# A tridiagonalisation with its rank-two update written as D u' + u X', guard and scale on ScalarE, and a root of its own square sum below 64 rows

**Profiler page.** The page is one execution under the profiler, slowest core; times in us unless marked ns, Lnnn a source line. Parts: engine busy times, 40 slices in busy tenths (PEclk is TensorE's granted clock), DMA queues, the critical chain, the costliest instruction groups (busy, mean ns, idle before and its releaser), DMA issues.

```text
span 597.8 us, 10763 instructions; the slowest of 8 cores (596.0 to 597.8 us)
## 1 busy us (share of the span) xinstructions
PE 413.8 (69%) x2334; PEld 321.8 (54%) x2334; DVE 543.4 (91%) x3657; ACT 305.3 (51%) x943; POOL 219.8 (37%) x707
## 2 busy tenths in 40 slices
PE   5888887777766655443178574562069999999994
PEld 4766666555444333222167473451046888888872
DVE  6999999999999999998997998999977998989884
ACT  4444444445444445445387571122013687778874
POOL 5444444444444444434334330001001154554433
PEclk9999999999999999999995576555558999999997
DMA  5910000000000000000000000000000001110113
GB/s 86 214 43 1 2 1 2 1 1 2 1 2 1 2 2 2 1 2 1 0 2 1 3 2 0 1 2 1 1 0 2 0 2 35 33 34 18 35 33 83
DMA packets 7104, 9.69 MB, mean 16 GB/s; under 512 B 2317, under 2 KB 2949, under 8 KB 7039
## 3 DMA queue, kind: packets, MB, share of 16 engines
q1 hardware_dynamic: 7039, 9.01, 6.7%
HBM read 5.07 MB, written 3.93 MB: 15 GB/s over the span
## 4 chain that ended last, share of the span: by engine, by line
DVE 46%; PE 33%; POOL 7%; ACT 7%; issue 5%; DMA 0%; POOLq 0%; DVEq 0%
DVE inv_pivots L581 8%; DVE Qt L585 6%; PE bank L1347 5%; PE bank L1391 4%; PE bank L1352 3%; PE bank L1354 3%; DVE reflect_cols L507 3%; PE bank L1353 3%; DVE refl L409 3%; POOL mcol L1084 3%; PE bank L1372 3%; DVE reflect_cols L409 2%; PE bank L1587 2%; ACT mrow_outer L1170 2%; POOL refl L1091 2%
## 5 line engine op out<-in xcount | busy, mean ns | idle before, releaser
L1182 ACT ACTIVATE refl<-refl,scale_back 118x1 f32<-118x1 f32 (+58 forms) x118 | 34.7, 294 | 97.4 <-DVE scale_back L503 97.4
L1084 POOL TENSOR_SCALAR mcol<-refl 118x1 f32<-118x1 f32 (+58 forms) x118 | 33.4, 283 | 84.3 <-DVE refl L513 81.4
L1372 PE MATMUL bank<-ident,mcol 118*118 118x118 f32 (+58 forms) x118 | 38.5, 326 | 36.6 <-POOL mcol L1084 34.8
L581 DVE RECIPROCAL inv_pivots<-Qt 120x14 f32<-120x14 f32 x354 | 60.9, 214 | 0.3
L1391 PE MATMUL bank<-ident,refl 119*119 119x119 f32 (+58 forms) x118 | 38.9, 330 | 32.1 <-POOL refl L1091 32.1
L1087 POOL TENSOR_TENSOR A<-A,urow_outer 118x118 f32<-118x118 f32 (+58 forms) x118 | 36.9, 313 | 50.0 <-ACT urow_outer L1166 50.0
L1347 PE MATMUL bank<-refl,reflect_cols 119*119 119x2 f32 (+58 forms) x236 | 42.8, 250 | 12.0 <-DVE reflect_cols L409 8.3
L1347 PEld LDWEIGHTS bank<-refl,reflect_cols 119*119 119x119 f32 (+58 forms) x236 | 32.6, 192 | 33.1 <-DVE reflect_cols L409 33.1
L585 DVE TENSOR_TENSOR Qt<-Dl,inv_pivots 120x14 f32<-120x14 f32 x354 | 49.1, 174 | 0.0
L1347 PE MATMUL bank<-refl 119*119 119x6 f32 (+58 forms) x236 | 41.8, 248 | 5.8 <-DVE refl L409 3.6
L1372 PEld LDWEIGHTS bank<-ident,mcol 118*118 118x118 f32 (+58 forms) x118 | 17.4, 147 | 46.6 <-POOL mcol L1084 46.0
(11 more groups left out here) (423 smaller groups left out, 1491.2 us busy)
## 6 DMA issues: line engine op xcount, KB each, us to landing
x_all<-in_x_dram SPq DMA_DIRECT2D x4, 960.0 KB, 19.8
out_dram<-o SPq DMA_DIRECT2D x16, 240.0 KB, 2.4
w_s<-in_L_gnn_W_dram SPq DMA_DIRECT2D x2, 256.0 KB
b_s<-in_L_gnn_b_dram SPq DMA_DIRECT2D x1, 240.0 KB
wo_s<-in_L_gnn_wo_w_dram SPq DMA_DIRECT2D x1, 60.0 KB
gwb<-in_L_gnn_g_w_dram SPq DMA_DIRECT2D x1, 60.0 KB
phb<-in_L_gnn_ph_w_dram SPq DMA_DIRECT2D x1, 60.0 KB
thb<-in_L_gnn_th_w_dram SPq DMA_DIRECT2D x1, 60.0 KB
```

Of the source, the lines that this page charges most:

```text
L581: step(dve.reciprocal(inv_pivots[:, s, :], Qt[:, i - 1, s, :]))
L1084: pool.tensor_scalar(mcol[0:n, :], refl[0:n, GAP_COL, n - 1:n], -0.5, refl[0:n, D_COL, n - 1:n], ALU.mult, ALU.subtract).then_inc(nm_ready, 1)
L1182: act.activation(refl[0:r, U_BESIDE, r - 1:r], refl[0:r, U_HAT, r - 1:r], ACT.Copy, scale=scale_back[0:r, k + 1:k + 2]).then_inc(beside_re ...
L1372: te.transpose(bank[7][0:n, 0:n], mcol[0:n, :].broadcast_to([n, n]), ident[0:n, 0:n]).then_inc(mrow_done, 1)
```

**Timings so far.**

- median of 3 runs: 599.47 us (599.28 to 600.11)
- profiled execution, time: 599.48 us
- profiled execution, span of its slowest core (core 4): 597.8 us
- busy share: PE / DVE / ACT / POOL: 69% / 91% / 51% / 37%
- granted TensorE clock, 15 to 300 us: 1.00 of full speed
- transposes of the passed-on column at 100 and 99 rows begin: 60.10 and 62.66 us, 2.56 us apart
- dots at 30 and 29 rows begin: 221.24 and 223.35 us, 2.11 us apart

**Task.**

```python
h = relu(layernorm(x))                       # x: 128 x 120 x 512
# first layer, on h and adj (120 x 120)
degv = A.sum(axis=0) + A.sum(axis=1) - diagonal(A)
dinv = degv ** (-0.5)
Ln = dinv[:, None] * (diag(degv) - A) * dinv[None, :]
_, U = eigh(Ln)
agg = einsum('vn,bvd->bnd', U, features)
out = relu(agg @ W1 + b1) @ W2 + b2
...                                          # attention with pooled keys, softmax, 1x1 convolutions, batch norm
z = w_y + out
x = x + einsum('nv,bvd->bnd', U, z) + z
# second layer: a layer norm, relu and a sparse mix of rows, added to x
```

**Change tried.** Before, half of the term with the diagonal's gap is put into both outer products: GpSimd forms a shared column `mcol` from GAP_COL and D_COL, and both outer products use it. After, the update is D u' + u X': VectorE writes the column change D and X = u * gap + D, and no column is formed on GpSimd; signs are turned so that GpSimd adds. The guard (delta minus the scaled product) and `scale_back` go from VectorE to ScalarE. From 84 rows on, VectorE scales the product ahead of the half sums and takes D ahead of the gap. Under 64 rows TensorE forms the square sum in a product of its own, ahead of the dots; ScalarE takes the root of that, and VectorE the reciprocal of the root.

```diff
+    OWN_SQUARES = 64
+    OWN_FROM = N - OWN_SQUARES
+    WIDE = 84
...
@@ VectorE, in reflect(k, n)
-                dve.wait_ge(dots_done, k + 1)
-                dve.reciprocal(inv_s, s_).then_inc(inv_s_ready, 1)
-                if k:
-                    dve.wait_ge(beside_ready, k)
-                step(dve.tensor_scalar(sign, pairs[:, 0:1], 0.0, 0.5, ALU.is_ge, ALU.subtract))
...
-                step(ttr(scratch[0:n, 0:4], refl[0:n, GAP_COL:U_HAT + 1, n - 1], dots, change))
-                dve.wait_ge(dve_steps, signed)
-                step(dve.tensor_tensor(signed_half_s, s_, sign, op=ALU.mult))
...
-                dve.wait_ge(root_ready, k + 1)
-                step(dve.reciprocal(root, inv_root))
-                dve.wait_ge(dve_steps, scaled)
-                step(stt(pre, inv_root.broadcast_to([n, 2]), signed_half_s, pairs, ALU.mult, ALU.add))
...
-                dve.wait_ge(z_done, k + 1)
-                stt(vcol, zcol, change, inv_root, ALU.add, ALU.mult).then_inc(v_ready, 1)
-                dve.wait_ge(dve_steps, half_sum)
-                step(stt(u1_norm[0:n, k, :], root.broadcast_to([n, 2]), sign, pre, ALU.mult, ALU.add))
...
-                dve.wait_ge(v_ready, k + 1)
-                step(dve.tensor_tensor(guard[0:r], deltaI[0:r, r - 1:r], vcol[0:r], op=ALU.subtract))
...
+                def take_change():
+                    if k:
+                        dve.wait_ge(x_ready, k)
+                    step(ttr(scratch[0:n, 0:3], refl[0:n, X_COL:U_HAT + 1, n - 1], dots, change))
+                    return here()
+
+                def scale_product():
+                    stt(vcol, zcol, change, inv_root, ALU.add, ALU.mult).then_inc(v_ready, 1)
+
+                if n >= OWN_SQUARES:
+                    dve.wait_ge(dots_done, k + 1)
+                    dve.reciprocal(inv_s, s_).then_inc(inv_s_ready, 1)
+                    if k:
+                        dve.wait_ge(beside_ready, k)
+                    signed = take_sign()
+                    changed = take_change()
+                    dve.wait_ge(dve_steps, signed)
+                    step(dve.tensor_tensor(signed_half_s, s_, sign, op=ALU.mult))
+                    scaled = here()
+                    dve.wait_ge(z_done, k + 1)
+                    dve.wait_ge(root_ready, k + 1)
+                    step(dve.reciprocal(root, inv_root))
+                    if n >= WIDE:
+                        dve.wait_ge(dve_steps, changed)
+                        scale_product()
+                    dve.wait_ge(dve_steps, scaled)
+                    step(stt(half_sums, inv_root.broadcast_to([n, 2]), signed_half_s, pairs, ALU.mult, ALU.add))
+                    half_summed = here()
+                    if n < WIDE:
+                        scale_product()
+                    dve.wait_ge(dve_steps, half_summed)
+                    step(stt(u1_norm[0:n, k, :], root.broadcast_to([n, 2]), sign, half_sums, ALU.mult, ALU.add))
+                    divisors = here()
+                else:
+                    if k:
+                        dve.wait_ge(beside_ready, k)
+                    dve.wait_ge(dots_done, k + 1)
+                    signed = take_sign()
+                    changed = take_change()
+                    dve.wait_ge(root_ready, k + 1)
+                    step(dve.reciprocal(inv_root, root))
+                    inverted = here()
+                    dve.wait_ge(dve_steps, signed)
+                    step(stt(half_sums, root.broadcast_to([n, 2]), sign, pairs, ALU.mult, ALU.add))
+                    dve.wait_ge(z_done, k + 1)
+                    step(dve.tensor_tensor(signed_half_s, s_, sign, op=ALU.mult))
+                    scaled = here()
+                    dve.wait_ge(dve_steps, inverted)
+                    scale_product()
+                    dve.wait_ge(dve_steps, scaled)
+                    step(stt(u1_norm[0:n, k, :], inv_root.broadcast_to([n, 2]), signed_half_s, half_sums, ALU.mult, ALU.add))
+                    divisors = here()
+                    dve.reciprocal(inv_s, s_).then_inc(inv_s_ready, 1)
...
-                dve.tensor_tensor(scale_back[0:n, k + 1:k + 2], inv_norm, root, op=ALU.mult).then_inc(scale_ready, 1)
-
-                dve.wait_ge(old_diagonal_done, k + 1)
-                dve.wait_ge(dve_steps, measured)
-                step(dve.tensor_scalar(gap_[0:r], Db[0:r, k + 1:k + 2], old_diagonal, -1.0, ALU.add, ALU.mult))
...
-                step(stt(refl[0:r, D_COL, r - 1:r], refl[0:r, COLUMN_A, r - 1:r], scale_back[0:r, k + 1:k + 2],
-                         refl[0:r, A_COLUMN, r - 1:r], ALU.mult, ALU.add))
-                dve.wait_ge(dve_steps, halved)
-                step(dve.tensor_tensor(refl[0:r, GAP_COL, r - 1:r], refl[0:r, U_HAT, r - 1:r], gap_[0:r], op=ALU.mult))
+                def take_gap():
+                    dve.wait_ge(old_diagonal_done, k + 1)
+                    dve.wait_ge(dve_steps, measured)
+                    step(dve.tensor_tensor(gap_[0:r], old_diagonal, Db[0:r, k + 1:k + 2], op=ALU.subtract))
+
+                def take_column_change():
+                    dve.wait_ge(scale_ready, k + 1)
+                    dve.wait_ge(acol_ready, k + 1)
+                    dve.wait_ge(a_ready, k + 2)
+                    stt(refl[0:r, D_COL, r - 1:r], refl[0:r, COLUMN_A, r - 1:r], scale_back[0:r, k + 1:k + 2],
+                        refl[0:r, A_COLUMN, r - 1:r], ALU.mult, ALU.add).then_inc(d_ready, 1)
+
+                if n >= WIDE:
+                    take_column_change()
+                    take_gap()
+                    dve.wait_ge(dve_steps, here())
+                else:
+                    take_gap()
+                    take_column_change()
+                    dve.wait_ge(d_ready, k + 1)
+                stt(refl[0:r, X_COL, r - 1:r], refl[0:r, U_HAT, r - 1:r], gap_[0:r], refl[0:r, D_COL, r - 1:r],
+                    ALU.mult, ALU.add).then_inc(x_ready, 1)
@@ GpSimd
-                    pool.tensor_scalar(mcol[0:n, :], refl[0:n, GAP_COL, n - 1:n], -0.5, refl[0:n, D_COL, n - 1:n],
-                                       ALU.mult, ALU.subtract).then_inc(nm_ready, 1)
@@ ScalarE
-                act.activation(urow_outer[0:n, 0:n], bank[6][0:n, 0:n], ACT.Copy, scale=mcol[0:n, :]).then_inc(urow_outer_ready, 1)
+                act.wait_ge(d_ready, k)
+                act.activation(urow_outer[0:n, 0:n], bank[6][0:n, 0:n], ACT.Copy, scale=refl[0:n, D_COL, n - 1:n]).then_inc(urow_outer_ready, 1)
...
+                else:
+                    act.wait_ge(square_sum_done, k - OWN_FROM + 1)
+                    act.activation(reflect_cols[0:n, ROOT:ROOT + 1], bank[4][0:n, 0:1], ACT.Sqrt).then_inc(root_ready, 1)
                 if k:
                     urow_product(k, n)
                     mrow_product(k, n)
+                act.wait_ge(v_ready, k + 1)
+                act.activation(bank[5][0:r, 0:1], reflect_cols[0:r, V_COL:V_COL + 1], ACT.Identity, bias=deltaI[0:r, r - 1:r],
+                               scale=-1.0).then_inc(guard_ready, 1)
+                act.wait_ge(inv_u1_ready, k + 1)
+                act.activation(scale_back[0:n, k + 1:k + 2], reflect_cols[0:n, INV_NORM:INV_NORM + 1], ACT.Copy,
+                               scale=reflect_cols[0:n, ROOT:ROOT + 1]).then_inc(scale_ready, 1)
@@ TensorE
-                te.transpose(bank[7][0:n, 0:n], mcol[0:n, :].broadcast_to([n, n]), ident[0:n, 0:n]).then_inc(mrow_done, 1)
+                te.wait_ge(x_ready, k)
+                te.transpose(bank[7][0:n, 0:n], refl[0:n, X_COL, n - 1:n].broadcast_to([n, n]), ident[0:n, 0:n]).then_inc(mrow_done, 1)
...
+                if n < OWN_SQUARES:
+                    mm(bank[4][0:n, 0:1], refl[0:n, COLUMN_A, n - 1:n].broadcast_to([n, n]), refl[0:n, COLUMN_A, n - 1:n]).then_inc(square_sum_done, 1)
+                mm(bank[1][0:n, 0:5], refl[0:n, COLUMN_A, n - 1:n].broadcast_to([n, n]), refl[0:n, U_HAT:ZERO + 1, n - 1]).then_inc(dots_done, 1)
```

More of the change, by code:

```diff
@@ L57, in spectral_attention_mix @@
      FIRST_SIGN, FIRST_HEAVIER, HEAVIER_SIGN, SIGN, COLUMNS) = range(23)
-    (HALF_SIGN, INV_S, SIGNED_HALF_S, INV_ROOT, ROOT, INV_U1, INV_NORM, V_COL, V_GUARDED, SHARE, GAP, CHANGE) = range(12)
-    GAP_COL, D_COL, U_BESIDE, U_HAT, U_AGAIN, COLUMN_A, A_COLUMN, UNIT, ZERO = range(9)
+    HALF_SIGN, SIGNED_HALF_S, INV_S, ROOT, INV_ROOT, INV_U1, INV_NORM, V_COL, SHARE, GAP, CHANGE = range(11)
+    X_COL, U_BESIDE, U_HAT, COLUMN_A, A_COLUMN, UNIT, ZERO, D_COL = range(8)
     ctx = ExitStack()
@@ L150, in spectral_attention_mix @@
         mrow_outer = sb("mrow_outer", [N, N])
-        refl = sb("refl", [N, 9, N])
+        refl = sb("refl", [N, D_COL + 1, N])
         scale_back = sb("scale_back", [N, STEPS + 1])
@@ L246, in spectral_attention_mix @@
         a_ready = sem("a_ready")
-        nm_ready = sem("nm_ready")
+        d_ready = sem("d_ready")
+        x_ready = sem("x_ready")
+        guard_ready = sem("guard_ready")
+        square_sum_done = sem("square_sum_done")
```

(60 more changed lines are left out.)

18 lines of the change are left out of this document (4 added, 14 removed).

**After the run.** New time over old: 1.0078, so slower.

The changed kernel takes 604.7 us (603.97 to 604.72; a fourth execution, 620.07 us with the cores of one die at a lower granted clock, is left out); its time over that of the kernel before is 1.0078 (95% interval 1.0063 to 1.0092): slower by 0.8%, outside the range forecast. The profiled execution took 603.97 us, with a span of 602.2 us on its slowest core (core 1); the granted TensorE clock was 1.00 from 10 to 280 us in both kernels, so the clock has no part in this.

A forecast was written before the change was run, and what follows sets the result against it. The prediction took one serial loop over engines, 118 steps long, to bound the kernel. Gains of 3.4 us and 5.6 us, together 9 us, took 599.5 to 590.5 us; it predicted 590 us, range 579 to 600 us.

The forecast's parts named there:

- 3.4 us at 64 rows and more: First outer product starts as the root ends, not after the shared column: 0.06 us a step over 56 steps.
- 5.6 us under 64 rows: Root skips the first reciprocal (0.19 us), VectorE gains one small operation (0.10 us): 0.09 us a step over 62 steps.
- the loop that was named: At 64 rows and more: root, first term, GpSimd's subtraction, next column, TensorE's transposes, next root; nearly as long, gaining 0.06 us.
- the branch over GpSimd: At 98 rows, through the second rank-one term: deleting GpSimd's shared column makes it about 0.35 us shorter.
- the term for the waits: Order of waits in VectorE's program: the prediction gave it no term, so nothing was counted.
- The other side that the prediction named: Added product delays dots 0.11 us, guard holds next column 0.05 us: about +13 us, less 5.6, 606 us; slower 0.13.

**Why the prediction was wrong.**

The forecast was 590 us, faster by 9 us: 3.4 us at 64 rows and more, because the first outer product could start at once after the root, and 5.6 us under 64 rows, because the root no longer waits for a reciprocal. Measured: 604.7 us, slower by 5.2 us. In the traces the steps from 119 to 64 rows took 3.0 us more, and those from 64 rows down 1.4 us more.

**The main cause.** The change puts VectorE's wait for the matrix product ahead of the reciprocal of the root, directly before the wait for the root. With that one wait moved back behind the reciprocal, and all else of the change kept, the kernel took 598.2 us, 6.5 us less and below the 599.5 us of before; the same line moved forward in the kernel before made it 605.9 us, 6.1 us more. The product has ended ahead of the root in either place, by 0.04 us at 119 rows and by 0.41 us at 11 rows in the kernel before with the line moved, and the delay is the same at both. What is added is an instruction: with two waits ahead of the reciprocal, the one for the root becomes an EVENT_SEMAPHORE of its own in VectorE's queue (21 ns, 56 times in the changed kernel, 118 times in the kernel before with the line moved, and not once at this place in the kernel before or with the wait moved back). The reciprocal starts 0.10 us after the root instead of 0.03. In the changed kernel, where VectorE's own operations set the step, each step of 64 rows and more is 0.05 us longer by it, 2.8 us directly. The other 3.0 us, in the stretch from 100 to 84 rows, come from what the delay lines up: GpSimd's updates follow the root by way of ScalarE and are not delayed by the reciprocal, while VectorE's operations are. VectorE's one-element product for the reflector column then starts together with GpSimd's update of A and takes as long as the update (0.39 us instead of 0.16, 14 steps of 16). With the delay away it starts 0.04 us before the update and takes 0.16 us.

**At 64 rows and more: the branch got shorter as claimed, but the loop that was named is not what mainly holds the step, and a term was left out.** The claim was that the branch over GpSimd gets much shorter while the step does not, since a second loop (root, first outer product, GpSimd's work on A, next column) is nearly as long, and that a step would gain 0.06 us. GpSimd's first update does come earlier, 0.58 us after the root's start at 97 rows instead of 0.69 at 98. But from 12 to 150 us GpSimd has 0.5 us of the changed kernel's chain of waits and VectorE 107 us; before it was 35 and 23. With the wait moved back GpSimd has 11 us and VectorE 84. So the step is held mainly by VectorE's own operations, one after the other. With the wait moved back, the steps from 119 to 64 rows took 134.9 us against 137.9 before: 2.9 us less, where 3.4 were forecast. That the sum comes near is in part luck: it was 0.12 us a step from 119 to 100 rows, less than 0.01 from 100 to 84 and 0.03 from 84 to 64, and not 0.06 in each. What failed is the term for the waits, put at nothing: I read the diff of VectorE's program for operations and not for the order of its waits, and took every operation's duration as fixed while one engine's instructions moved against the other's. The collision could be foreseen in kind: in the kernel before, the guard (two SBUF inputs) had just that stretch beside GpSimd's first update, as these rows of its timeline at 99 rows show:

```profile
61.81 0.42 POOL L1087 TENSOR_TENSOR A<-A,urow_outer 99x99 f32<-99x99 f32 x1 [0.46 <-ACT urow_outer L1166]
61.89 0.36 DVE L488 TENSOR_TENSOR reflect_cols<-deltaI,reflect_cols 98x1 f32<-98x1 f32 x1
```

There it cost little: the projection on TensorE ended at 62.39 us in any case, and the operation that needs both it and the reciprocals began at 62.43. Moving the guard to ScalarE took the harmless collision away, and shortening the branch made a harmful one. The Trainium skill, SBUF — State Buffer, Who interferes with whom, names the condition: two SBUF inputs on VectorE against a SBUF read by GpSimd. By that rule, the trace agrees in the run where the column was formed with its second tensor in PSUM: 0.21 us beside a running update.

**Under 64 rows: the sign was wrong, +1.4 us instead of -5.6.** The step of the prediction was "root earlier by 0.19, one more small operation 0.10, so 0.09 a step". That size may well be right: without the branch that has the own square sum the changed kernel took 614.8 us, 10 us more, and of these an estimated 4.4 us are the pair of waits that this run brings into the same steps (measured in the kernel before, from 64 rows down), which leaves 6 us, 0.10 us a step. What failed is what I did not count at all, the column work that came from GpSimd to VectorE. Before, VectorE wrote two columns that did not need one another, and GpSimd added them, under 64 rows off the path; now VectorE forms D and then X = u * gap + D, and X stalls for D: 0.24 us from one start to the next instead of 0.13. All of it stands ahead of the sign and the reciprocal of the root, so at 10 rows the root is done at 267.62 and used at 267.88. When X did not have to wait for D under 64 rows (D was left out of X), the kernel took 600.3 us, 4.4 us less; from 20 rows down, where the reflector column was hardly held in either run, that was 0.10 us a step. Under 64 rows GpSimd held the reflector column in 29 of 62 steps, 2.6 us of stretching; without the wait for D it was 11 steps and 1.2 us, so a part of the 4.4 us belongs to the collision.

**The other side that the prediction named.** It gave 606 us, if the added product delays the dots by 0.11 us and the guard holds the next column. The time came out near, by another way. The delay of the dots is there: at 29 rows square sum and dots together take 0.36 us, where the dots took 0.26; from 63 to 40 rows the dots end last, and there removing X's wait gave only 0.02 us a step (0.4 us over 23). The guard holds nothing: at 98 rows ScalarE wrote it by 64.22 us, and VectorE used it at 65.12; in every step from 118 rows down it was written at least 0.2 us before VectorE came to wait for it.

What stays open: the rest under 64 rows. By the estimate above the change, its own square sum aside, costs 7.3 us there, and freeing X of its wait gave 3.9 us of the trace from 64 rows down. Two more places have the same separate wait instruction, both new in the changed kernel, and neither was tried alone. Ahead of the sign, where the waits for a ScalarE column and for the dots stand together, the sign starts 0.10 to 0.11 us after the dots' end from 63 to 40 rows; the operation that followed the dots before started 0.03 to 0.04 us after them. Ahead of D three waits stand together in all 118 steps, and there the instruction takes 50 ns. Open is also why single steps, those of 99 and 93 rows among them, are 0.2 to 0.3 us longer than their neighbours in the changed kernel, with the wait moved back as well.

**What to carry to other kernels.**

In a serial loop of small operations, read a diff for where waits stand and not only for operations: keep the wait that ends last alone, directly ahead of the operation that it holds, and put those already met elsewhere; here one line was worth 6 us in 600. The trace shows such a pair as an EVENT_SEMAPHORE at the wait's own line. When work is taken off another engine's branch, look at what its instructions will now run beside, and which of them read SBUF on GpSimd while VectorE reads two tensors from it. An addition moved to the engine that bounds the loop is not free because it was hidden elsewhere, least of all when it needs the result of the operation just ahead of it.

**What the runs showed of the hardware.**

- A VectorE operation on 96 lanes and one element, with both tensors in SBUF, took 0.39 us when it started 0.01 us behind a GpSimd operation of 0.39 us, and 0.16 us, on 100 lanes, when it started 0.01 us ahead of one, which then took 0.42 us instead of 0.40. With one of its tensors in PSUM it took 0.21 us, 0.02 us behind the start of one.
- VectorE starts the next operation 0.08 us after a tensor_tensor on one column and 0.13 us after a scalar_tensor_tensor; an operation that needs the result of the scalar_tensor_tensor ahead of it starts 0.24 us after it.
- A second wait ahead of the one that ends last delayed VectorE's reciprocal from 0.03 or 0.04 us to 0.10 or 0.11 us after the root's end, in both kernels and in every step of 64 rows and more; the last wait is then an EVENT_SEMAPHORE of 21 ns in VectorE's queue, which starts 0.04 us after the root's end, and the reciprocal starts 0.06 us after its start. Ahead of the scaled product, whose waits were met by the time, the same instruction cost nothing to be seen: the product started 0.08 us after VectorE's reciprocal with it and without it.
- A total can look like a rival's forecast for a wrong reason: forming u with one SBUF input left the time at 604.1 us, because the steps from 100 to 84 rows got 0.17 us shorter by the end of the collision and all 118 got 0.05 us longer. Only the length of each step tells it.
